# Graph kernel, 1 core: second hop and first layer norm as a software pipeline over 25 node blocks, on five engines

**Profile.** How to read it: one execution, slowest core, us unless ns; L and a number is a source line. 1 busy time by engine, 2 the same in 40 slices (tenths; PEclk the granted TensorE clock), 3 DMA queues, 4 the chain that set the end, 5 groups by cost and what they waited for, 6 DMA issues and landing times.

```text
span 1311.6 us, 39466 instructions
## 1 busy us (share of the span) xinstructions
PE 1161.4 (89%) x12560; PEld 918.6 (70%) x12560; DVE 931.6 (71%) x3052; ACT 762.0 (58%) x1212; POOL 600.8 (46%) x601
## 2 busy tenths in 40 slices
PE   6888888888599664999999999999999999999993
PEld 5333333333289553888898889888989898989983
DVE  7788888888746766667756776677666766676664
ACT  6676666666410113666666666666666666667551
POOL 4000000000000002777777777777777777777750
PEclk9999999999879997999999999999999999999997
DMA  3000000000100002211121112111121112111111
GB/s 87 4 2 2 2 2 2 2 2 2 14 10 19 11 10 63 58 42 44 40 53 44 41 41 50 46 41 40 41 56 41 41 41 56 41 40 41 25 21 25
DMA packets 39776, 40.75 MB, mean 31 GB/s; under 512 B 25323, under 2 KB 25932, under 8 KB 39657
## 3 DMA queue, kind: packets, MB, share of 16 engines
q0 software_dynamic: 18432, 18.91, 7.7%
q1 hardware_dynamic: 18007, 20.33, 5.7%
q10 hardware_dynamic: 3282, 0.82, 0.4%
HBM read 36.94 MB, written 2.39 MB: 30 GB/s over the span
## 4 chain that ended last, share of the span: by engine, by line
PE 61%; DVE 15%; issue 9%; DVEq 7%; ACT 4%; POOL 2%; DMA 2%; ACTq 0%; SPq 0%; POOLq 0%
PE ps L864 24%; PE ps L872 16%; PE ps L850 13%; DVE u L992 6%; DVE adj L1002 3%; DVEq L996 3%; PE ps L804 3%; ACT adj L601 2%; POOL adj L423 2%; DVEq L992 2%; PE ps L862 1%; PE ps L781 1%; PE ps L729 1%; PE ps L692 1%; DVEq L999 1%
## 5 line engine op out<-in xcount | busy, mean ns | idle before, releaser
L423 POOL DMA_INDIRECT adj<-x_rows,idx x576 | 583.9, 1014 | 321.1 <-issue 163.6
L1209 DVE TENSOR_SCALAR adj<-adj,u 125x1024 f16<-125x1024 f16 x580 | 250.3, 486 | 221.9 <-PE ps L864 220.7
L864 PE MATMUL ps<-u,adj 125*128 125x128 f16 x5800 | 348.7, 220 | 0.5
L864 PEld LDWEIGHTS ps<-u,adj 125*128 125x128 f16 x5800 | 333.5, 98 | 20.9 <-issue 12.7
L1199 DVE TENSOR_SCALAR adj<-u,key 128x576 f16<-128x576 f16 x808 | 252.2, 379 | 2.4 <-DVE adj L1189 0.7
L582 ACT COPY adj<-ps 128x576 f32<-128x576 f32 x202 | 129.9, 643 | 192.3 <-PE ps L850 192.3
L850 PE MATMUL ps<-adj 128*128 128x288 f16 x1616 | 225.2, 287 | 17.9 <-DMA adj<-x_rows,idx 13.5
L729 PE MATMUL ps<-u 128*128 128x450 f16 x808 | 194.2, 363 | 48.9 <-ACT u L476 41.3
L992 DVE TENSOR_SCALAR u<-iota_k,u 128x450 f16<-128x450 f16 x808 | 215.3, 331 | 1.0 <-issue 0.9
L872 PE MATMUL ps<-adj,u 128*64 128x126 f32 (+1 forms) x1856 | 205.6, 270 | 0.7 <-ACT adj L582 0.7
L872 PEld LDWEIGHTS ps<-adj,u 128*64 128x64 f32 x1856 | 198.7, 136 | 3.9 <-ACT adj L582 1.0
(11 more groups left out here) (170 smaller groups left out, 609.8 us busy)
## 6 DMA issues: line engine op xcount, KB each, us to landing
adj<-in_src SPq DMA_DIRECT2D x29, 448.0 KB
adj<-x_rows,idx POOLq DMA_INDIRECT x576, 2.5
u<-lo_terms SPq DMA_DIRECT2D x202, 3.0 KB
adj<-in_src SPq DMA_DIRECT2D x29, 52.0 KB
lo_terms<-u SPq DMA_DIRECT2D x2, 384.0 KB
xs<-in_x ACTq DMA_DIRECT2D x1, 700.0 KB
x_rows<-u SPq DMA_DIRECT2D x25, 28.0 KB
u<-u SPq DMA_DIRECT2D x1, 512.0 KB, 4.3
```

The source lines that it names most:

```text
L423: pool.indirect_dma_start(got16[:, s, j, :], None, x1_rows, bass.IndirectOffsetOnAxis(ap=idx[:, s, j:j + 1], axis=0)).then_inc(MSG.got[s], 16)
L864: last = pe.matmul(ps[:, 5 + c // J, c % J * P:(c % J + 1) * P], masks[0:LO, (z * HI + h) % RING, c * P:(c + 1) * P], split1[0:LO, h, :], ...
L1209: dve.tensor_scalar(masks[0:LO, (z * HI + h) % RING, :], picks16[0:LO, z, :], nodes_at[0:LO, h:h + 1], None, ALU.is_equal).then_inc(MSG.dv ...
```

**Old kernel.**

| | us |
|---|---|
| median of 3 runs (lowest to highest) | 1311.78 (1309.72 to 1314.69) |
| the profiled execution: its time | 1313.43 |
| its span in the trace | 1311.6 |
| PE busy over the span | 1161.4 (89%) |
| DVE busy over the span | 931.6 (71%) |
| second hop and first norm, from the first product of the second hop to the last subtraction (L1142) | 421.4 to 508.4 |
| of it, window 424 to 508: PE / DVE / ACT / POOL busy | 51.38 / 58.49 / 15.71 / 0.00 of 84.00 |
| granted TensorE clock in that window | 0.99 of full speed |
| cast to the high part (L1141) in this stage | x25, mean 195 ns |
| TensorE transpose of x1 (L819) in this stage | x25, mean 302 ns |

**Task.**

```python
# layer 0: two hops of normalised aggregation, then a linear map
deg_inv_sqrt = where(deg > 0, rsqrt(deg), 0)
norm = deg_inv_sqrt[row] * deg_inv_sqrt[col]
h = x
for _ in range(2):
    h = segment_sum(norm[:, None] * h[row], col, n)
x = layernorm(x + relu(h @ W.T + b))          # "the first norm"
# layer 1: relational layer, 32 edge types
out = segment_sum(messages(x[src], edge_type, rel_weight), dst) / max(in_degree, 1)
x = layernorm(x + out + x @ self_weight + bias)
```

**Change tried.** VectorE's work of a block is cut into functions (`sum_of`, `scaled_of`, `variance_of`, `root_of`, `normed_of`), which the loop calls for block q and block q + 1 in turn. The base row is made by GpSimd in two operations (a multiplication by `dinv_s`, then the addition of the bias), one block ahead. The high part is made by ScalarE, the low part by GpSimd. TensorE takes the product of block q + 2, the transpose of block q - 1 and the self product of block q - 2 in one turn. ScalarE's copies are moved back by one turn to match. `tmp` alternates between two slots for the relu result. In the branches that aren't taken a semaphore (`made`) is merged with another (`shift`); that part of the diff is left out here.

```diff
@@ -408,10 +408,25 @@
             many = pool.value_load(passes[0:1, 2:3], min_val=0, max_val=1)
             for S in EDGE:
                 with pool.If(many != 0):
-                    pool.wait_ge(S.made, 1)
+                    pool.wait_ge(S.shift, 2)
                     pool.iota(iota_2, [[1, KW2]], base=0, channel_multiplier=0, allow_small_or_imprecise_dtypes=True).then_inc(S.iota, 1)
                     pool.wait_ge(S.stored, 16)
                     gather_all(S, feature_dram)
+
+            pool.wait_ge(hop2_settled, 1)
+            pool.wait_ge(biases_loaded, 48)
+
+            def base_of(q):
+                pool.tensor_scalar(prop[0:LO, q, :], prop[0:LO, q, :], dinv_s[0:LO, q:q + 1], None, ALU.mult).then_inc(base_ready, 1)
+                pool.wait_ge(base_ready, 2 * q + 1)
+                pool.tensor_tensor(prop[0:LO, q, :], prop[0:LO, q, :], bvec[0:LO, :], ALU.add).then_inc(base_ready, 1)
+
+            base_of(0)
+            for q in range(HI):
+                if q + 1 < HI:
+                    base_of(q + 1)
+                pool.wait_ge(high_kept, q + 1)
+                pool.tensor_tensor(x1_all[0:LO, q, 1, :], x1[0:LO, q % 2, :], x1_all[0:LO, q, 0, :], ALU.subtract).then_inc(parts_ready, 1)
 
             pool.wait_ge(rows_stored, 32 * HI)
             m1 = pool.value_load(passes[0:1, 0:1], min_val=1, max_val=N)
...
@@ -554,14 +569,24 @@
                 act.wait_ge(self_product, q + 1)
                 act.activation(xs[0:LO, q, :], ps[0:LO, 4 + q % 2, 0:D], ACT.Copy, scale=divisor[0:LO, q:q + 1]).then_inc(self_kept, 1)
 
-            deviation(0)
-            for q in range(HI):
-                if q < HI - 1:
-                    deviation(q + 1)
+            def high_of(q):
+                act.wait_ge(x1_ready, q + 1)
+                act.copy(x1_all[0:LO, q, 0, :], x1[0:LO, q % 2, :]).then_inc(high_kept, 1)
+
+            def x1T_copy_of(q):
                 act.wait_ge(x1_transposed, q + 1)
                 act.copy(x1T[0:D, q % 2, :], ps[0:D, 2 + q % 2, 0:LO]).then_inc(x1T_copied, 1)
+
+            deviation(0)
+            for q in range(HI + 1):
+                if q < HI:
+                    high_of(q)
+                if q + 1 < HI:
+                    deviation(q + 1)
                 if q >= 1:
-                    self_kept_of(q - 1)
+                    x1T_copy_of(q - 1)
+                if q >= 2:
+                    self_kept_of(q - 2)
             self_kept_of(HI - 1)
 
             m1 = act.value_load(passes[0:1, 0:1], min_val=1, max_val=N)
...
@@ -814,15 +839,23 @@
             edge_by_edge(HOP2)
             hop(0, split2, HI)
             hop(1, split2, HI + 1)
-            for q in range(HI):
+            def x1_transpose_of(q):
                 pe.wait_ge(x1_ready, q + 1)
                 pe.transpose(ps[0:D, 2 + q % 2, 0:LO], x1[0:LO, q % 2, :], ident[0:LO, 0:LO]).then_inc(x1_transposed, 1)
-                if q < HI - 2:
-                    hop(q + 2, split2, HI + q + 2)
+
+            def self_product_of(q):
                 pe.wait_ge(x1T_copied, q + 1)
                 if q >= 2:
                     pe.wait_ge(self_kept, q - 1)
                 pe.matmul(ps[0:LO, 4 + q % 2, 0:D], x1T[0:D + 1, q % 2, :], self_part, start=True, stop=True).then_inc(self_product, 1)
+
+            for q in range(HI + 2):
+                if q < HI - 2:
+                    hop(q + 2, split2, HI + q + 2)
+                if 1 <= q <= HI:
+                    x1_transpose_of(q - 1)
+                if q >= 2:
+                    self_product_of(q - 2)
 
             m1 = pe.value_load(passes[0:1, 0:1], min_val=1, max_val=N)
             pe.wait_ge(self_kept, HI)
...
@@ -1170,20 +1203,51 @@
                     step(dve.memset(x1T[D:D + 1, :, :], 1.0))
             edge_by_edge(HOP2, use_sums)
 
+            dve.nop().then_inc(hop2_settled, 1)
+
+            def marked(ins):
+                steps[0] += 1
+                ins.then_inc(dve_step, 1)
+                return steps[0]
+
+            def sum_of(q):
+                dve.wait_ge(hop_product, HI + q + 1)
+                dve.tensor_reduce(tmp[0:LO, 0, :], ps[0:LO, (HI + q) % 2, 0:2 * D].rearrange("p (k d) -> p d k", k=2), axis=AX.X, op=ALU.add).then_inc(hop_read, 1)
+
+            def scaled_of(q):
+                dve.wait_ge(base_ready, 2 * q + 2)
+                dve.wait_ge(hop_read, HI + q + 1)
+                return marked(dve.scalar_tensor_tensor(tmp[0:LO, 0, :], tmp[0:LO, 0, :], dinv_s[0:LO, q:q + 1], prop[0:LO, q, :], ALU.mult, ALU.add))
+
+            def variance_of(q, scaled):
+                dve.wait_ge(dve_step, scaled)
+                step(dve.scalar_tensor_tensor(tmp[0:LO, 1 + q % 2, :], tmp[0:LO, 0, :], 0.0, xs[0:LO, q, :], ALU.max, ALU.add))
+                step(dve.bn_stats(stats[0:LO, :], tmp[0:LO, 1 + q % 2, :]))
+                dve.bn_aggr(mv[0:LO, 2 * (q % 2):2 * (q % 2) + 2], stats[0:LO, :]).then_inc(variance_ready, 1)
+
+            def root_of(q):
+                dve.wait_ge(root_ready, q + 2)
+                return marked(dve.reciprocal(rstd[0:LO, q % 2:q % 2 + 1], rstd[0:LO, q % 2:q % 2 + 1]))
+
+            def normed_of(q, root):
+                if q >= 2:
+                    dve.wait_ge(x1_transposed, q - 1)
+                    dve.wait_ge(parts_ready, q - 1)
+                dve.wait_ge(dve_step, root)
+                dve.tensor_scalar(x1[0:LO, q % 2, :], tmp[0:LO, 1 + q % 2, :], mv[0:LO, 2 * (q % 2):2 * (q % 2) + 1], rstd[0:LO, q % 2:q % 2 + 1], ALU.subtract, ALU.mult).then_inc(x1_ready, 1)
+
+            sum_of(0)
+            variance_of(0, scaled_of(0))
             for q in range(HI):
-
-                step(dve.scalar_tensor_tensor(prop[0:LO, q, :], prop[0:LO, q, :], dinv_s[0:LO, q:q + 1], bvec[0:LO, :], ALU.mult, ALU.add))
-                hop_sum(HI + q)
-                step(dve.scalar_tensor_tensor(tmp[0:LO, 0, :], tmp[0:LO, 0, :], dinv_s[0:LO, q:q + 1], prop[0:LO, q, :], ALU.mult, ALU.add))
-                step(dve.scalar_tensor_tensor(tmp[0:LO, 1, :], tmp[0:LO, 0, :], 0.0, xs[0:LO, q, :], ALU.max, ALU.add))
-                step(dve.bn_stats(stats[0:LO, :], tmp[0:LO, 1, :]))
-                dve.bn_aggr(mv[0:LO, 2 * (q % 2):2 * (q % 2) + 2], stats[0:LO, :]).then_inc(variance_ready, 1)
-                dve.wait_ge(root_ready, q + 2)
-                step(dve.reciprocal(rstd[0:LO, q % 2:q % 2 + 1], rstd[0:LO, q % 2:q % 2 + 1]))
-                step(dve.tensor_scalar(x1[0:LO, q % 2, :], tmp[0:LO, 1, :], mv[0:LO, 2 * (q % 2):2 * (q % 2) + 1], rstd[0:LO, q % 2:q % 2 + 1], ALU.subtract, ALU.mult))
-                dve.nop().then_inc(x1_ready, 1)
-                two_parts(lambda k: x1_all[0:LO, q, k, :], x1[0:LO, q % 2, :])
-                dve.nop().then_inc(parts_ready, 1)
+                if q + 1 < HI:
+                    sum_of(q + 1)
+                root = root_of(q)
+                if q + 1 < HI:
+                    scaled = scaled_of(q + 1)
+                normed_of(q, root)
+                if q + 1 < HI:
+                    variance_of(q + 1, scaled)
+            dve.wait_ge(x1_ready, HI)
 
             m1 = dve.value_load(passes[0:1, 0:1], min_val=1, max_val=N)
             step(dve.memset(accT, 0.0))
```

More of the change, by code:

```diff
@@ L82, in __init__ @@
     def __init__(self, sem, name):
-        self.made = sem(name + "_made")
         self.stored = sem(name + "_stored")
@@ L276, in build @@
         next_windows_set, many_ready, many_transposed, flag_ready = (sem(n) for n in ("next_windows_set", "many_ready", "many_transposed", "flag_ready"))
+        hop2_settled, base_ready, high_kept = (sem(n) for n in ("hop2_settled", "base_ready", "high_kept"))
         MSG = MessageSignals(sem)
@@ L330, in _ @@
                 with sp.If(many != 0):
-                    sp.wait_ge(EDGE[k].made, 1)
+                    sp.wait_ge(EDGE[k].shift, 2)
                     sp.dma_start(feature_dram.rearrange("(h l) d -> l h d", l=LO), features[0:LO, :, :]).then_inc(EDGE[k].stored, 16)
@@ L532, in _ @@
                 with act.If(many != 0):
-                    act.wait_ge(EDGE[k].made, 1)
+                    act.wait_ge(EDGE[k].shift, 2)
                     number_all(EDGE[k])
@@ L791, in edge_by_edge @@
                     pe.matmul(ps[:, 3, 0:GP], onesrow, shift_row, start=True, stop=True).then_inc(EDGE[k].spread, 1)
-                    pe.wait_ge(EDGE[k].made, 1)
+                    pe.wait_ge(EDGE[k].shift, 2)
                     add_up_all(EDGE[k])
-                    pe.wait_ge(EDGE[k].shift, 2)
+                    pe.wait_ge(EDGE[k].shift, 3)
             edge_by_edge(DEG)
@@ L1112, in edge_by_edge @@
                         then(dve.memset(ones, 1.0))
-                    dve.nop().then_inc(S.made, 1)
+                    dve.nop().then_inc(S.shift, 1)
                     sum_all(S)
```

**Outcome.** The kernel now needs 2.4% less time.

The changed kernel takes 1280.91 us (median of 9 runs, 1275.51 to 1294.08), the kernel before 1314.38 us (median of 10 runs, 1309.72 to 1316.64). The ratio is 0.9758, with a 95% interval of 0.9725 to 0.9792: 2.4% faster, about 32 us by the ratio and 33.5 us between the medians.

The account below looks back on a forecast made before the run. VectorE's serial chain bounds the kernel before at 3.40 us a block; TensorE would bind the changed one at 2.35. Saving 1.05 us over 25 blocks, less about 0.5, gives 1311.8 - 25.5 = 1286 us, range 1279 to 1297.

Parts of the forecast that it names:

- What bounds the kernel before: In the normed-block stage, VectorE's serial chain sets 3.40 us a block, 25 times; TensorE needs 2.21 us, then waits.
- The marker instructions: On VectorE, an estimated three semaphore-raising instructions of about 0.15 us each go, saving 0.4 us a block together.
- GpSimd's ring: Normed block, ScalarE's high part, GpSimd's low part and base row, VectorE's scaling and norm: about 2.1 us with hand-overs.
- TensorE's turn: Self product, transpose and hop take 2.21 us without pause; with waits the longest after the change, 2.35 us a block.
- VectorE's own turn: VectorE's time per block after the change: 3.40 - 0.71 - 0.36 - 0.4, or about 1.95 us.
- The sum: Over the stage's 25 blocks: 3.40 - 2.35 = 1.05 us each, 26 us, less about 0.5 for fill and drain.
- all of it arrives at the end: The next stage is unchanged, so the whole stage gain reaches the total: 1311.8 - 25.5 = 1286 us.
- The strongest way to the other side: GpSimd's operations take 0.9 us each, not 0.3: about 3.8 us a block, ending near 1322 us; slower by over 0.5%: 0.03.

Follow-up runs that it names:

- direct hand-overs on VectorE alone: Kernel before, with VectorE's operations raising semaphores themselves and a block's first sum not waiting for the block before; no pipeline or offload: 3.00 us a block, 1319.45 us, ratio 0.9929.

**Why the prediction was nearly right, and where it missed.**

**The cause, outright.** The stage was bound by VectorE's chain of dependent operations, and the change filled that chain's gaps: a block went from 3.43 to 2.01 us, which took 33.9 us out of the stage. Taken apart: with VectorE's semaphores raised by the operations themselves, and only the waits behind the marker instructions gone with them, a block took 3.00 us. With the software pipeline and TensorE's new order beside that, but all of VectorE's work left on VectorE, it took 1.84 us. With the offload to GpSimd and ScalarE as well, as in the change, it took 2.01 us. So the pipeline carries the gain, and the offload in the form that it has here, with the base row made one block ahead, gives 0.17 us a block back. With the offload and the base row made two blocks ahead, as VectorE had it in the 1.84 us, a block took 1.69 us: in that form the offload is worth 0.15 us.

**What bounds the kernel before** was named as VectorE's serial chain, with TensorE waiting. That was right: direct hand-overs on VectorE alone brought 0.43 us a block.

**The marker instructions** were put at 0.4 us a block, worked out from gaps of 0.15 us. They and the waits with them measured 0.43 us.

**GpSimd's ring** (norm, high part, low part, base row, scaling, next norm) was put at 2.1 us, below TensorE's turn. It is 2.03 us, and it was this ring that bound. The size came out by errors that cancel: GpSimd's operations were put at 0.3 to 0.35 us each and took 0.445, 0.318 and 0.307, but the norm starts 0.20 us after the start of the scaling, before that row's 0.284 us are over, and the hand-overs are 0.03 to 0.08 us.

**TensorE's turn** is the step that failed. The prediction said that TensorE would bind with 2.35 us a block, from 2.21 us of work without a pause in the trace of before. With the base row made two blocks ahead, TensorE ran without a pause, and its turn was 1.74 us. The larger part of the difference is a wait that was taken for work. In the kernel before the self product starts at 459.41, and these rows follow:

```profile
459.86 0.11 PEld L819 LDWEIGHTS ps<-ident,u 125*64 125x64 f32 x1 [0.17 <-DVEq L1184]
459.87 0.30 PE L819 MATMUL ps<-ident,u 125*64 125x125 f32 x1
```

The transpose waits for VectorE's marker behind the norm (L1184), and 0.46 us pass from the start of the self product to the next start on TensorE. In the run with the base row two blocks ahead 0.17 us pass (452.57 to 452.74). That is 0.29 us of the 0.47 us. Another 0.16 us come from taking the end of a row for the time at which TensorE can begin the next: in the changed kernel the product of 25 matmuls has a length of 1.60 us (456.15 to 457.75), and the transpose starts 1.43 us after it (457.58). TensorE's turn has to be measured from start to start, and where nothing holds it. The Trainium skill, in "TensorE: Matmul & The Clock Gate", Step-by-step: what each phase is for, states that the drain of one matmul overlaps the fill of the next. The trace agrees in kind: the transpose starts 0.17 us before the product's row ends.

**VectorE's own turn** was put at 1.95 us, from durations less the filled waits. It was at most 1.59 us: with the base row two blocks ahead, the early blocks, whose products lay ready, followed each other at that distance. With all ten operations back on VectorE the block took 1.84 us, although their mean durations add up to 2.3 us. Here too, starts count and not lengths.

**The sum.** A gain of 1.05 us a block was expected, and 1.42 us was measured (3.43 to 2.01). From the first normed block to the second layer's first matmul on gathered rows the gain was 33.9 us, where 25.5 us had been forecast. The step that "all of it arrives at the end" was right only in part: the second layer took 3.5 us longer in the profiled execution, 2.8 us before the last transposes and 0.7 us from them on, each behind a stretch at a lower granted clock than in the kernel before. The forecast was 1286 us, and the median came to 1280.91 us. That the total lies so near is in part luck, as the clock took back part of a gain that had been put 8.4 us too small.

**The strongest way to the other side** was GpSimd at 0.9 us an operation. They took a third to a half of that, but the engine was the right one to watch: GpSimd's ring bound. With the base row made one block earlier, and nothing else changed, the ring opened and a block fell to 1.69 us.

**The order on TensorE** was not priced apart. It had to be: the changed kernel with the old order took 2.70 us a block, 0.69 us more, and more even than block by block with the offload (2.30 us).

**What to carry to other kernels.**

Where one engine works through a chain of short dependent operations, put the next block's independent work into its gaps before giving work away; the trace of such a chain shows the price in the gaps, not in the busy share. List the rings that a pipeline makes, each with its hand-overs, take every turn from start to start, and ask for each operation given to another engine how many blocks ahead it can be made: here the step from one block ahead to two was worth 0.32 us a block, and without it the offload cost time. When a consumer moves ahead by a block, its producer's place in its own queue has to move as well.

**What was not expected of the hardware.**

- VectorE's operations on 125x64 start 0.07 to 0.23 us apart where neighbours belong to different blocks and no wait holds them, and 0.25 to 0.39 us apart where each needs the one before (0.25 and 0.27 us from 458.71 over 458.96 to 459.23 in the changed kernel, 0.39 us from the sum at 453.22 to the scaling at 453.61 with direct hand-overs alone). The same ten operations per block took 3.00 us in one order and 1.84 us in another, where TensorE's order was changed too; 0.36 us of the longer one is the wait for ScalarE's root. The Trainium skill, in "VectorE: DVE Perf Modes", Rules for kernel authors, advises for chained operations to minimise their count and not the semaphores. On operations this short the order and the waits counted at an equal count, and the measurement decides.
- GpSimd's multiplication by a per-partition scalar (0.445 us) took longer than its addition of two tensors (0.318 us) on the same 125x64. Its subtraction took 0.307 us where VectorE needed 0.225 us in the kernel before.
- With the base row two blocks ahead, VectorE's scaling took 0.334 us on the mean instead of 0.284 us. What decides is how near it starts to GpSimd's addition of the bias. Where the addition started up to 0.05 us before the scaling or up to 0.03 us behind it, the scaling took 0.35 to 0.43 us (0.43 us at 454.77, the addition from 454.80 to 455.12). Where the addition started 0.08 to 0.12 us behind, the scaling kept its 0.28 to 0.29 us, and the addition took 0.35 to 0.39 us instead of 0.32. The Trainium skill, in "GPSIMD Engine Reference", Specifications, tells of SBUF interfaces shared with VectorE and of contention with VectorE instructions that read two SBUF inputs. The trace agrees: the scaling is such an instruction.
- After a like pause of TensorE in the second layer (2.25 and 2.51 us of waiting for gathered rows) the granted clock fell to 0.50 (1.2 GHz) for most of about 7 us in one profile and stayed at 1.00 in the other. The same 66 matmuls took 7.9 us in the one and 4.8 us in the other. With the waits for gathered rows, 12.9 to 32.0 us in identical code, this spreads the times of one kernel by more than a small change is worth.
